# One block of each softmax quad summed by an accumulating DMA instead of by two engines

**Profile.** One profiled execution on the slowest core, in us unless ns is written; L12 is line 12 of the kernel. 1 busy time (PEld: TensorE's weight loads), 2 busy tenths in 40 slices (PEclk: granted clock), 3 DMA queues, 4 the chain that ended last, 5 costly groups with the idle time before them and its releaser, 6 DMA issues.

```text
span 646.3 us, 8691 instructions
## 1 busy us (share of the span) xinstructions
PE 575.8 (89%) x3060; PEld 207.2 (32%) x3060; DVE 510.5 (79%) x673; ACT 353.0 (55%) x670; POOL 387.1 (60%) x156
## 2 busy tenths in 40 slices
PE   1669967998899999999999999999999989886897
PEld 1556632241222222222222222222222212313565
DVE  4477854589899899989998999899989944755675
ACT  2232233440276776676667676767677768561421
POOL 1200006640099889999999899989998988530000
PEclk9969979695599999999999999999999989998799
DMA  6000004650000000200300300300210030030011
GB/s 165 1 1 0 1 1 112 144 134 0 1 2 1 3 2 5 15 2 2 19 1 3 19 1 2 18 2 2 10 11 2 4 17 2 2 17 1 1 32 32
DMA packets 19689, 12.70 MB, mean 20 GB/s; under 512 B 9730, under 2 KB 17026, under 8 KB 19650
## 3 DMA queue, kind: packets, MB, share of 16 engines
q1 hardware_dynamic: 16818, 8.20, 10.6%
q0 software_dynamic: 1440, 3.15, 1.9%
q10 hardware_dynamic: 1392, 0.85, 0.5%
HBM read 2.59 MB, written 1.05 MB: 6 GB/s over the span
## 4 chain that ended last, share of the span: by engine, by line
PE 77%; DVE 15%; issue 3%; ACT 2%; DMA 1%; SPq 1%; POOL 0%; DVEq 0%; ACTq 0%
PE ps L813 18%; PE ps L770 18%; PE ps L803 15%; DVE mpart L558 7%; PE ps L828 5%; PE ps L668 5%; PE ps L677 4%; PE ps L741 3%; PE ps L654 2%; ACT prob L392 2%; PE ps L759 1%; DMA x<-x_in 1%; PE ps L846 1%; PE ps L737 1%; DVE bsum L592 1%
## 5 line engine op out<-in xcount | busy, mean ns | idle before, releaser
L392 ACT ACTIVATE prob<-ps 128x512 f32<-128x512 f32 x512 | 270.4, 602 | 149.8 <-PE ps L803 113.6
L558 DVE TENSOR_REDUCE mpart<-ps 128x1 f32<-128x1024 f32 x256 | 303.8, 1216 | 39.2 <-PE ps L770 38.3
L322 POOL TENSOR_TENSOR bsum<-bsum,prob 128x1728 f32<-128x1728 f32 (+1 forms) x62 | 230.1, 3711 | 14.8 <-ACT prob L392 6.0
L770 PE MATMUL ps<-Ks,Qs 96*128 96x512 f16 x512 | 184.1, 410 | 15.6 <-DVE mpart L558 10.5
L803 PE MATMUL ps<-Qs,Ks 98*128 98x512 f16 x512 | 173.1, 384 | 4.3 <-ACT prob L392 3.6
L318 POOL TENSOR_TENSOR bsum<-prob 128x1728 f32<-128x1728 f32 (+1 forms) x31 | 115.3, 3719 | 67.8 <-ACT prob L392 67.8
L813 PE MATMUL ps<-prob,V 128*32 128x512 f32 x1024 | 136.9, 607 | 0.2 <-ACT wide L397 0.2
L592 DVE TENSOR_REDUCE bsum<-prob 128x80 f32<-128x320 f32 (+1 forms) x124 | 104.8, 855 | 25.6 <-ACT prob L392 24.2
L770 PEld LDWEIGHTS ps<-Ks,Qs 96*128 96x128 f16 x512 | 41.6, 99 | 185.4 <-DVE mpart L558 127.1
L803 PEld LDWEIGHTS ps<-Qs,Ks 98*128 98x128 f16 x512 | 48.7, 98 | 74.3 <-ACT prob L392 26.7
L290 POOL DMA_DIRECT2D Ks<-prob x12 | 6.1, 515 | 74.2 <-DVE prob L546 73.9
(11 more groups left out here) (99 smaller groups left out, 312.0 us busy)
## 6 DMA issues: line engine op xcount, KB each, us to landing
rcol<-osum SPq DMA_DIRECT2D x112, 2.0 KB, 1.7
orec<-orow SPq DMA_DIRECT2D x28, 64.0 KB, 5.8
x<-x_in SPq DMA_DIRECT2D x4, 256.0 KB, 5.5
out<-x SPq DMA_DIRECT2D x4, 256.0 KB, 2.3
Ks<-prob SPq DMA_DIRECT2D x13, 64.0 KB, 2.8
Ks<-prob POOLq DMA_DIRECT2D x12, 64.0 KB, 2.5
Ks<-prob SPq DMA_DIRECT2D x6, 128.0 KB, 3.3
Ks<-prob POOLq DMA_DIRECT2D x6, 128.0 KB, 4.2
```

The lines of the kernel that those rows point to most:

```text
L322: gp.tensor_tensor(bsum[:, u % 2, cols], bsum[:, u % 2, cols], prob[:, s0 + n, cols], ALU.add).then_inc(s_add, 1)
L392: act.activation(prob[:, step % NP, j * BK:(j + 1) * BK], ps[:, ring_of_score(e), :], ACT.Exp, scale=SCALE).then_inc(s_p, 1)
L558: dve.reduce_max(mpart[:, col, half:half + 1], pair(m), axis=AX).then_inc(s_maxed, 1)
L770: last = mm(ps[:, at + k, :], Qs[0:SK, qb, hd, t * P:(t + 1) * P], Ks[0:SK, hd, j * BK:(j + 1) * BK], start=True, stop=True)
```

**Timings so far.**

| | before |
|---|---|
| time, median of 3 runs | 647.53 us |
| time of the profiled execution | 648.07 us |
| its span in the profile | 646.3 us |
| TensorE busy | 575.8 us (89%) |
| VectorE busy | 510.5 us (79%) |
| GpSimd busy | 387.1 us (60%) |
| ScalarE busy | 353.0 us (55%) |
| mean granted TensorE clock | 0.932 |

**Task.**

```python
x = x + attn_a(layernorm(x))
x = x + ffn(layernorm(x))
x = x + attn_b(layernorm(x))
x = x + ffn(layernorm(x))

# attn_b, q, k, v of shape (1, 2048, 8 heads, 32)
scores = jnp.einsum('bqhd,bkhd->bhqk', q, k) * scale
attn = jax.nn.softmax(scores, axis=-1)
out = jnp.einsum('bhqk,bkhd->bqhd', attn, v)
```

**Modification.** The first three blocks of a quad are added by GpSimd over all 2048 columns, with two adds. The fourth is added to `bsum` by a DMA that GpSimd issues, with an accumulating write (`accum_op`), over 128 rows of 8 KB. VectorE adds nothing any more. The total of each quad waits for the DMA; those of the last quads stand at `4 * u + 8` like the others (the last at step 127), where they stood at `4 * u + 6`. ScalarE, before it refills a slot, waits for the adds that read it, and for the fourth slot for the DMA.

```diff
--- before.py
+++ after.py
@@ -130,7 +130,8 @@
             sem(n) for n in ("s_sm", "s_maxed", "s_mcol", "s_mT", "s_mneg", "s_mrow"))
 
         s_se, s_p, s_pv = sem("s_se"), sem("s_p"), sem("s_pv")
-        s_add, s_cols, s_sum = sem("s_add"), sem("s_cols"), sem("s_sum")
+        s_add, s_sum = sem("s_add"), sem("s_sum")
+        s_acc = [sem(f"s_acc{n}") for n in range(2)]
         s_osum, s_rcp, s_rrow, s_orec = (sem(n) for n in ("s_osum", "s_rcp", "s_rrow", "s_orec"))
         s_rin = [sem(f"s_rin{n}") for n in range(2)]
         s_oraw, s_oT, s_oL = sem("s_oraw"), sem("s_oT"), sem("s_oL")
@@ -171,17 +172,8 @@
             return m // PAIRS - 1 if m > PAIRS and m % PAIRS == 1 else None
 
 
-        PIECES = 4
-
-        def piece(u):
-            return 80 if u < QUADS - 4 else 256 if u < QUADS - 1 else 0
-
-        def gp_columns(u):
-            return CH - PIECES * piece(u)
-
-
         def step_of_total(u):
-            return 4 * u + (8 if u < QUADS - 4 else 6)
+            return min(4 * u + 8, STEPS - 1)
 
 
         def scores_before(u):
@@ -311,15 +303,17 @@
                 gp.tensor_tensor(o, o, orec[:, :], ALU.mult).then_inc(s_oT, 1)
 
             for u in range(QUADS - 1):
-                cols, s0 = slice(0, gp_columns(u)), 4 * u % NP
+                s0 = 4 * u % NP
                 gp.wait_ge(s_p, 16 * u + 8)
                 if u >= 2:
                     gp.wait_ge(s_sum, u - 1)
-                gp.tensor_tensor(bsum[:, u % 2, cols], prob[:, s0, cols], prob[:, s0 + 1, cols], ALU.add).then_inc(s_add, 1)
-                for n in (2, 3):
-                    gp.wait_ge(s_p, 16 * u + 4 * n + 4)
-                    gp.wait_ge(s_add, 3 * u + n - 1)
-                    gp.tensor_tensor(bsum[:, u % 2, cols], bsum[:, u % 2, cols], prob[:, s0 + n, cols], ALU.add).then_inc(s_add, 1)
+                gp.tensor_tensor(bsum[:, u % 2, :], prob[:, s0, :], prob[:, s0 + 1, :], ALU.add).then_inc(s_add, 1)
+                gp.wait_ge(s_p, 16 * u + 12)
+                gp.wait_ge(s_add, 2 * u + 1)
+                gp.tensor_tensor(bsum[:, u % 2, :], bsum[:, u % 2, :], prob[:, s0 + 2, :], ALU.add).then_inc(s_add, 1)
+                gp.wait_ge(s_p, 16 * u + 16)
+                gp.wait_ge(s_add, 2 * u + 2)
+                gp.dma_start(bsum[:, u % 2, :], prob[:, s0 + 3, :], accum_op=ALU.add).then_inc(s_acc[u % 2], 16)
                 if u >= 6 and u % 4 == 2:
                     normalise(u // 4 - 1)
 
@@ -410,8 +404,10 @@
                     act.wait_ge(s_lows[4], 16 * 12)
                 if step >= NP:
                     act.wait_ge(s_pv, step - NP + 1)
-                    act.wait_ge(s_add, 3 * ((step - NP) // 4) + (1, 1, 2, 3)[step % 4])
-                    act.wait_ge(s_cols, PIECES * ((step - NP) // 4 + 1))
+                    q = (step - NP) // 4
+                    act.wait_ge(s_add, 2 * q + (1, 1, 2, 2)[step % 4])
+                    if step % 4 == 3:
+                        act.wait_ge(s_acc[q % 2], 16 * (q // 2 + 1))
                 for j in range(HPG):
                     exponential(step, j)
                     if step > KB and step % KB == 1 and j == 2:
@@ -582,16 +578,6 @@
                 dve.wait_ge(s_mneg, 2 * c + 2)
                 dve.sem_inc(s_maxed, 1)
 
-            def sum_columns(u, n):
-                s0, w = 4 * u % NP, piece(u)
-                if n == 0:
-                    dve.wait_ge(s_p, 16 * (u + 1))
-                    if u >= 2:
-                        dve.wait_ge(s_sum, u - 1)
-                at = gp_columns(u) + n * w
-                dve.tensor_reduce(bsum[:, u % 2, at:at + w], prob[:, s0:s0 + 4, at:at + w].rearrange("p k q -> p q k"),
-                                  AX, ALU.add).then_inc(s_cols, 1)
-
             def reciprocals(c):
                 dve.wait_ge(s_rin[0], 128 * (c + 1))
                 dve.wait_ge(s_rin[1], 128 * (c + 1))
@@ -612,12 +598,6 @@
             for step in range(STEPS):
                 for m in reduces_of(step):
                     maximum(m)
-                u, n = step // 4 - 1, step % 4
-                if 0 <= u < QUADS - 4:
-                    sum_columns(u, n)
-                elif u >= 0 and n < 2:
-                    sum_columns(u, 2 * n)
-                    sum_columns(u, 2 * n + 1)
                 if step > KB and step % KB == 8:
                     reciprocals(step // KB - 1)
                 if step in (STEPS - 10, STEPS - 6):
@@ -816,8 +796,7 @@
                 last.then_inc(s_pv, 1)
 
             def total(u):
-                pe.wait_ge(s_add, 3 * (u + 1))
-                pe.wait_ge(s_cols, PIECES * (u + 1))
+                pe.wait_ge(s_acc[u % 2], 16 * (u // 2 + 1))
                 in_ring = u < QUADS - 4
                 if in_ring:
                     wait_for_ring(scores_before(u) + u)
```

**Forecast.** With VectorE relieved, TensorE was taken to set the pace at 12.6 us a quad: 647.5 - 10.5 (0.39 us over 27 quads) + 2 (tail) = 639 us, range 629 to 668.

**After the run.** New time over old: 1.0571, so slower.

The kernel became slower: 684.61 us median (684.14 to 685.2, 4 runs) against 647.57 us (646.41 to 649.05, 4 runs), a ratio of 1.0571 (95% interval 1.0548 to 1.0594), 37 us lost. The span of the profiled execution is 682.3 us.

A forecast was written before the change was run, and what follows sets the result against it.

The forecast's parts named there:

- the tighter engine: Steady loop: VectorE fills 12.66 of a quad's 12.99 us; relieved of 2.94, it leaves TensorE setting 12.6, 10.5 us gained.
- no bound: GpSimd goes from three adds of 3.86 us to two of 4.57, 9.1 us, plus issuing a DMA; it sets no pace.
- fit into 10: Second block's exponentials to total: about six steps, 19 us; less two adds, 10 us are left for the 8.7 us DMA.
- The factor of two: DMA from prob onto bsum: 4.3 us for a plain copy, 8.7 us if each accumulating byte costs two reads.
- The tail would lose 2 us net: Tail: six shorter steps, 14.4 us, against 17.8 for adds and DMA; less an earlier wait there, 2 us lost net.
- the stall of 3.4 us: Tail: six steps of about 2.4 us, 14.4 us, must hold 9.1 + 8.7 = 17.8 us of adds and DMA.
- The way to slower: Accumulating DMA takes 13 us; a quad becomes 14.7 us, 27 add 47 us, about 695 us; slower had chance 0.30.
- it just fits: Steady loop: the accumulating DMA, 8.7 us, against 10 us left before the total once GpSimd's two adds are done.

**Why the prediction was wrong.**

The forecast was 639 us and faster; it came out at 684.6 us. The main cause: the 1 MB accumulating DMA of each quad (four steps) takes 5.3 us of all 16 DMA engines, and beside it the small DMAs of SyncE's queue come late. These carry the reciprocals of the softmax's sums (`orow`, then `orec`), the next sums (`rcol`), and behind them the two rows of score maxima (`mh`, `ml`) that TensorE needs to begin a chunk of 16 steps. TensorE waits 33.9 us for these rows in six waits, and several microseconds at half clock follow a wait. That it is the traffic is shown: with the same order, waits and number of packets but 8 KB in place of 1 MB, which leaves most of the fourth block out of the sums, the time was 0.986 of the kernel before and no such wait was left; with 512 KB it was 1.0075, with the full 1 MB 1.057.

- VectorE was the tighter engine, and without its sums TensorE would set a quad at 12.6 us instead of 12.99, 10.5 us over 27 quads. Right, and the size was near. In the middle of a chunk a quad took 12.22 us instead of 12.58. The net gain shows in the kernel with the 8 KB DMA: 12.49 us for the mean quad, 13.7 us less than before over the 26 quads from the first total to the last chunk's, and 642.8 to 635.4 us for the whole, in which the tail is slower (the traces are from two chips; the one of before is from that on which it took 647.6 us).
- GpSimd, with two adds of 4.57 us, would be no bound. Right: 4.53 us each, busy 51% of the span.
- The DMA would take 4.3 us as a plain copy, 8.7 us with accumulation, and fit into 10. Right in kind, too long in size: it landed in 7.3 us (median), and between 200 and 500 us one total waited for it, 0.3 us. The factor of two was near: the engines spent 5.3 us on it, 2.8 on a plain copy. That it comes from a second read is not shown. The Trainium skill, "DMA: Bandwidth & Descriptors", section "Anatomy of one DMA — SWDGE (gpsimd) path", fits a plain transfer by 2.0 us plus its bytes at 436 GB/s, an estimate of 4.4 us here; the plain copy of 1 MB took 4.8 us and the accumulating one 7.3, so the trace agrees for the plain one alone.
- The tail would lose 2 us net. About so: from the first total of the last chunk to the end it took 115.5 us against 112.7, 2.8 us more (116.2 with the 8 KB DMA). The last total but one waited 3.2 us for the DMA, near the stall of 3.4 us that was forecast.
- The way to slower was to be a DMA of 13 us that holds up the totals. It was not that: the totals of the steady loop were not held up.
- The step that failed is the one that took the DMA as a latency of its own chain, "it just fits", and did not ask who else uses the DMA engines. The trace of before had the other half: from the first issue of `orow` to that of `mh` SyncE took 15.75 us, `ml` landed at about 373.9 us, and the scores that need it began at about 376.1, a slack of 2.2 us. The change made that stretch 6.7 us longer and, by the faster steps, also shortened the time that it has. No term of the forecast sum held this; it cost 33.9 us of waits and the half clock behind them.

A part of the loss lay in the order of the queue: when the maxima went ahead of four other small DMAs the ratio was 1.041, and when they had ScalarE's queue to themselves 1.016. Even there the 4 KB of `ml` took 7.2 us to land, against 1.8 on SyncE's queue in the kernel before. The Trainium skill, same page, section "Queues, rings and completion order", says that each DMA engine takes turns between the queues, a packet at a time; a queue of one's own would thus still be beside the others' packets. This run fits that and does not show it, as no run has ScalarE's queue without the big DMA.

How the loss divides between the waits and the half clock can be estimated. From the first total to that behind the sixth wait the changed kernel took 372.0 us and the one with the 8 KB DMA 323.9. Of the 48.1 us, 33.9 are the waits; 14.2 are left, 2.4 for each wait, and TensorE worked for about 5 us at 0.50 behind each, which fits. It stays open whether the clock is all of that rest, as no run held the clock alone. Nor was it separated whether the small DMAs wait in the engines' queues or for access to the memory.

**What to carry to other kernels.**

Work moved to a DMA does not go to a free engine: here the small DMAs, which carry a chain (rows, sums, flags), paid for it in latency. Before such a move, find each short DMA in the stretch, follow what waits for it, and read its slack; here 3 us more per landing, against a slack of 2.2 us, cost more than an engine's relief gave. Moving the last of the short DMAs to a second queue took back much of the loss (1.057 to 1.016); taking the traffic away took back all of it (0.986).

**What the runs showed of the hardware.**

- An accumulating DMA from SBUF to SBUF, 128 rows of 8 KB in float32, took 5.3 us of all 16 DMA engines against 2.8 for a plain copy of the same packets, and landed in 7.3 us against 4.8.
- DMAs of 2 KB on SyncE's queue landed in 4.8 us beside it instead of 1.7; beside a plain 1 MB or an accumulating 512 KB, which take 2.8 us of the engines each, in 3.3 and 3.2. On ScalarE's queue beside it DMAs of 4 KB took 5.8 and 7.2 us; that queue was not measured without it.
- The issues also take longer then: four of `orow` on SyncE's queue 4.01 us, eight of `rcol` 11.97, against 2.44 and 8.91 before and 2.44 and 8.94 with the 8 KB DMA. On a compute engine's queue an issue stands ahead of that engine's work: those of `ml` held ScalarE for 1.6 to 3.4 us.
- During each of the six waits of 4.6 to 6.8 us with an idle TensorE its granted clock fell to 0.50 and stayed there for about 5 us of the work behind it; eight matmuls took 1.94 us instead of 1.06. In the kernel with the rows on ScalarE's queue it stayed at 1.00 after four waits of about 1.3 us. Waits between went either way: with the plain copy it fell to 0.50 after one of 2.1 us and stayed at 1.00 after one of 2.8 us. Two stretches of that kernel, first behind the wait of 2.8 us and then behind that of 2.1:

```profile
272.00:274.00 2.00, 2.00 (x16) 0.70 (x8) 0.74 (x1) 1.47 (x3) 1.50 (x1) 1.00 0.03 8
...
324.00:326.00 2.00, 2.00 (x12) 0.20 (x4) 0.00 (x0) 0.00 (x0) 1.44 (x2) 0.50 0.00 0
```
